# Moving weight splitting between the stages of a cross-attention and routed feed-forward kernel

## What was changed

The fill's order holds for steps below 5 instead of below 3: TensorE transposes a new tile before the scores, and VectorE now writes the low row before the maxima in all of these steps, where before it did so in step 0 alone. ScalarE's work of the fill is cut into pieces that are placed one by one. The high and low parts of five experts' `w1`/`w3` are made as ten half pieces in the attention steps 29 to 36; the low parts of the last three, and those of `w2`, are spread one per shared step, and the table operations lie in three gaps between unit steps instead of two. GpSimd's sums take quads 5, 7 and 6 first, each as four operations of 256 columns.

```diff
         LAG = 4
-        FILL = 3
+        FILL = 5
...
         pe_steps = {("U", 2, 0): 0, ("U", 4, 0): 1, ("U", 7, 0): 2}
-        act_steps = {("U", 2, 0): 0, ("U", 4, 1): 1, ("U", 7, 1): 2}
+        row_steps = {("U", 2, 0): 0, ("U", 4, 0): 1, ("U", 7, 0): 2}
+        exp_steps = {("U", 4, 1): (0, 0), ("U", 5, 0): (0, 1), ("U", 7, 1): (1, 0)}
         dve_steps = {("U", 3, 0): 0, ("U", 4, 0): 1, ("U", 7, 0): 2}
+
+        high_at = {29: (0,), 30: (1,), 31: (2,), 32: (3,), 33: (4, 5), 34: (6, 7), 35: (8, 9)}
+        low_at = {30: (0,), 32: (1,), 33: (2, 3), 34: (4, 5, 6, 7), 35: (8,), 36: (9,)}
...
             return 1 + [k == kind and a <= j < a + n for k, a, n in w_plan].index(True)
+
+        early_quads = [NA // QUAD, NT // QUAD - 1] + list(range(NA // QUAD + 1, NT // QUAD - 1))
+        sum_order = early_quads + [q for q in range(NT // QUAD) if q not in early_quads]
+
+        def summed(q):
+
+            return sum_order.index(q) + 1
...
                 sp.wait_ge(shared_row_out[m], 16 * len(range(m, NA, YRING)))
-            for q in range(NT // QUAD):
+            for q in sum_order:
                 b, j = divmod(q * QUAD, TPB)
...
                 if q < NA // QUAD:
-                    sp.wait_ge(both_ok, q + 1)
+                    sp.wait_ge(both_ok, summed(q))
                 else:
...
                     gather(u + ahead)
-            for q in range(NT // QUAD):
-                both = [sums[:, i, q, :, :].rearrange("p a d -> p (a d)") for i in range(2)]
+            for q in sum_order:
                 pool.wait_ge(sums_in[q], 32)
-                pool.tensor_tensor(both[0], both[0], both[1], ALU.add).then_inc(both_ok, 1)
+                for i in range(QUAD):
+                    row, other = (sums[:, n, q, i, :] for n in range(2))
+                    last = pool.tensor_tensor(row, row, other, ALU.add)
+                last.then_inc(both_ok, 1)
...
                 act.activation(xTh[:, t % 2, :], ps[:, 0, 0:D], ACT.Copy).then_inc(xTh_ok, 1)
+
+            def exp_heads(t, first, end):
+                p = t % 2
+                wait(act, nmax_ok, t + 1)
+                wait(act, inv_ok, t - 1)
+                wait(act, PT_ok, 2 * t - 2)
+                for h in range(first, end):
+                    act.activation(prob[:, p, h * NK:(h + 1) * NK], ps[:, s_bank(p) + h // 8, h % 8 * NK:(h % 8 + 1) * NK],
+                                   ACT.Exp, bias=nmax[:, p, h - HS:h - HS + 1], scale=SCALE,
+                                   accum_out=hsum[:, p, h:h + 1])
+
+            def exp_rest(t):
+                p = t % 2
+                wait(act, sub_ok, t + 1)
+                act.activation(prob[:, p, 0:HS * NK], prob[:, p, 0:HS * NK], ACT.Exp, scale=SCALE).then_inc(exp_ok, 1)
...
                 t = s
-                if has(t, NT):
+                if has(t, NT) and t != 3:
                     high_row(t)
...
                 if has(t, NT):
-                    p = (par + 1) % 2
-                    wait(act, nmax_ok, t + 1)
-                    wait(act, inv_ok, t - 1)
-                    wait(act, PT_ok, 2 * t - 2)
-                    for h in range(HS, HEADS):
-                        act.activation(prob[:, p, h * NK:(h + 1) * NK], ps[:, s_bank(p) + h // 8, h % 8 * NK:(h % 8 + 1) * NK],
-                                       ACT.Exp, bias=nmax[:, p, h - HS:h - HS + 1], scale=SCALE,
-                                       accum_out=hsum[:, p, h:h + 1])
-                    wait(act, sub_ok, t + 1)
-                    act.activation(prob[:, p, 0:HS * NK], prob[:, p, 0:HS * NK], ACT.Exp, scale=SCALE).then_inc(exp_ok, 1)
+                    exp_heads(t, HS, HEADS)
+                    exp_rest(t)
...
                 bank = ps[:, plan_bank[c], :]
-                if (kind, j, i) in act_steps:
-                    s = act_steps[kind, j, i]
-                    tile_step(s, s % 2)
+                if (kind, j, i) in row_steps:
+                    s = row_steps[kind, j, i]
+                    if s > 0:
+                        normed(s + 1)
+                    high_row(s)
+                if (kind, j, i) in exp_steps:
+                    t, half = exp_steps[kind, j, i]
+                    exp_heads(t, *((HS, HS + 4) if half == 0 else (HS + 4, HEADS)))
+                    if half == 1:
+                        exp_rest(t)
                 if kind == "C":
...
                     leave(c, Uh[:, 2 * i:2 * i + 2, j, :], bank.rearrange("p (b d) -> p b d", b=2)).then_inc(pre_act, 1)
+            high_row(3)
+            exp_heads(1, HS + 4, HEADS)
+            exp_rest(1)
             act.wait_ge(pre_pe, NPRE)
...
                 tile_step(s, par)
-                if 33 <= s < 33 + EARLY13:
-                    high13(s - 33)
+                for n in high_at.get(s, ()):
+                    high13(n // KD, n % KD)
                 if s == 9:
...
-            def high13(e):
+            def high13(e, k):
                 act.wait_ge(raw13_in[e], 32)
...
                     act.wait_ge(eid_ok, 1)
-                for k in range(KD):
-                    act.activation(w13h[:, e, k, :], w13_raw[:, e, k, :], ACT.Copy).then_inc(w13_hi, 1)
+                act.activation(w13h[:, e, k, :], w13_raw[:, e, k, :], ACT.Copy).then_inc(w13_hi, 1)
...
                     high2(2 * s - 1)
-                if isinstance(s, int) and 5 <= s < 5 + E - EARLY13:
-                    high13(s - 5 + EARLY13)
+                if isinstance(s, int) and 8 <= s < 8 + E - EARLY13:
+                    high13(s - 8 + EARLY13, 0)
+                    high13(s - 8 + EARLY13, 1)
...
-                for part in (low_rows, maxima) if s == 0 else (maxima, low_rows):
+                for part in (low_rows, maxima) if s < FILL else (maxima, low_rows):
                     part()
...
                               chosen[:, :, :], gv[:, :, 0:n], rank[:, :, :])
-                if s >= 35:
-                    low13(s - 35)
-
-            def low13(e):
-                for k in range(KD):
-                    wait(dve, w13_hi, KD * e + k + 1)
-                    last = dve.tensor_tensor(w13l[:, e, k, :], w13_raw[:, e, k, :], f32(w13h[:, e, k, :]), ALU.subtract)
-                last.then_inc(w_lo, 1)
+                for n in low_at.get(s, ()):
+                    low13(n // KD, n % KD)
+
+            def low13(e, k):
+                wait(dve, w13_hi, KD * e + k + 1)
+                dve.tensor_tensor(w13l[:, e, k, :], w13_raw[:, e, k, :], f32(w13h[:, e, k, :]), ALU.subtract).then_inc(w_lo, 1)
...
+            unit_low_at = {15: (10,), 16: (11,), 17: (12,), 18: (13,), 19: (14, 15)}
             dve.wait_ge(small_in, 80)
...
                     row = sums[:, 0, NT // QUAD - 1, t - RD, :]
-                    dve.wait_ge(both_ok, NT // QUAD)
+                    dve.wait_ge(both_ok, summed(NT // QUAD - 1))
                     dve.wait_ge(Y_ok, t + 1)
...
                     dve.tensor_tensor(hid[:, p, 0:H], uv[:, 0, :], uv[:, 1, :], ALU.mult).then_inc(z_ok, 1)
-                if isinstance(s, int) and 5 <= s < 5 + E:
-                    low2(s - 5)
-                if isinstance(s, int) and 5 + E <= s < 5 + E + E - 3:
-                    low13(s - 5 - E + 3)
+                if isinstance(s, int) and 7 <= s < 7 + E:
+                    low2(s - 7)
+                if isinstance(s, int) and s in unit_low_at:
+                    for n in unit_low_at[s]:
+                        low13(n // KD, n % KD)
                 q = s - NALL + NT // QUAD - 2 if isinstance(s, int) else -1
...
                     row = sums[:, 0, q, :, :].rearrange("p a d -> p (a d)")
-                    dve.wait_ge(both_ok, q + 1)
+                    dve.wait_ge(both_ok, summed(q))
                     dve.wait_ge(z_row_ok, z0 + QUAD)
...
             link(dve.tensor_reduce(ends, upto_tiles[:, :, :], AX.X, ALU.add))
+            unit_step(4, 4)
             link(dve.tensor_tensor(passed8[:, :, :], unit_no[:, :].unsqueeze(2).to_broadcast([P, NU, E]),
...
             link(dve.tensor_reduce(passed, passed8[:, :, :], AX.X, ALU.add))
-            unit_step(4, 4)
+            unit_step(5, 5)
             link(dve.tensor_tensor(begin8[:, :, :], passed8[:, :, :], tiles.unsqueeze(1).to_broadcast([P, NU, E]), ALU.mult))
             link(dve.tensor_reduce(begun, begin8[:, :, :], AX.X, ALU.add))
+            unit_step(6, 6)
             link(dve.tensor_tensor(local, unit_no[:, :], begun, ALU.subtract))
...
                                      in1=step_experts[:, 4:4 + NU], op0=ALU.mult, op1=ALU.add).then_inc(eid_ok, 1)
-            unit_steps(dve, unit_step, begun=5)
+            unit_steps(dve, unit_step, begun=7)
...
                         pe.wait_ge(eid_ok, 1)
-                        pe.wait_ge(w_lo, 2 * E)
+                        pe.wait_ge(w_lo, (1 + KD) * E)
                     both = pe.value_load(step_experts[0:1, bass.ds(s - R0, 1)], min_val=0, max_val=E * E - 1)
...
                 if is_routed(s - 4, routed):
```

## The program it belongs to

```python
x = x + xattn(layernorm(x), ctx, Wq, Wk, Wv, Wo, bo)
x = x + ffn(layernorm(x), ...)

def xattn(x, context, Wq, Wk, Wv, Wo, bo):
    q, k, v = x @ Wq, context @ Wk, context @ Wv      # 16 heads of 64
    attn = softmax(einsum('bqhd,bkhd->bhqk', q, k) * scale)
    return einsum('bhqk,bkhd->bqhd', attn, v) @ Wo + bo

def ffn(xf, ...):
    scores = softmax(xf @ gate_w.T)
    _, idx = top_k(scores + gate_b, 2)
    rw = zeros.at[rows, idx].add(take(scores, idx))
    h = silu((xf @ w1[e] + b1[e]) * (xf @ w3[e] + b3[e]))      # H = 352
    y = sum_e rw[e] * (h @ w2[e] + b2[e])
    z = silu((xf @ sw1 + sb1) * (xf @ sw3 + sb3)) @ sw2 + sb2  # the shared expert
    return y + z
```

## The kernel as it stood

| what | value |
|---|---|
| median of 3 runs | 707.52 us |
| profiled execution | 707.94 us, span 706.2 us |
| TensorE (PE) busy | 660.5 us (94%) |
| VectorE (DVE) busy | 530.5 us (75%) |
| GpSimd (POOL) busy | 426.9 us (60%) |
| ScalarE (ACT) busy | 391.6 us (55%) |
| HBM traffic | 111 GB/s over the span |

### Its profile

How to read it: one execution, slowest core, us unless ns; L and a number is a source line. 1 busy time by engine, 2 the same in 40 slices (tenths; PEclk the granted TensorE clock), 3 DMA queues, 4 the chain that set the end, 5 groups by cost and what they waited for, 6 DMA issues and landing times.

```text
span 706.2 us, 16787 instructions
## 1 busy us (share of the span) xinstructions
PE 660.5 (94%) x4658; PEld 620.0 (88%) x4659; DVE 530.5 (75%) x1072; ACT 391.6 (55%) x1245; POOL 426.9 (60%) x495
## 2 busy tenths in 40 slices
PE   7977999999999999947999999999999999999976
PEld 7875998889898888847898999999999999999966
DVE  4876887888888987768999666666666666666796
ACT  5965778777777677655643444444444444444432
POOL 5724545754488777653564077767777777775281
PEclk9998999999999999968999999999999999999999
DMA  8201363255447886529422144444444444455694
GB/s 240 48 9 30 105 211 98 87 170 164 124 119 158 164 137 137 132 67 195 74 64 76 40 68 73 75 75 74 68 74 71 71 73 74 74 104 91 177 412 172
DMA packets 77044, 79.03 MB, mean 112 GB/s; under 512 B 21738, under 2 KB 70228, under 8 KB 76980
## 3 DMA queue, kind: packets, MB, share of 16 engines
q1 hardware_dynamic: 56932, 53.66, 29.4%
q0 software_dynamic: 15760, 18.96, 16.0%
q10 hardware_dynamic: 4288, 5.64, 2.3%
HBM read 47.22 MB, written 31.01 MB: 111 GB/s over the span
## 4 chain that ended last, share of the span: by engine, by line
PE 57%; DMA 11%; SPq 9%; issue 7%; DVE 6%; ACT 6%; POOL 3%; ACTq 0%; DVEq 0%; POOLq 0%
PE ps L1299 46%; DMA slots_scratch<-record,slot 7%; SPq L568 5%; SPq L569 4%; PE ps L1364 3%; PE ps L1508 3%; ACT prob L833 2%; DMA xin<-in_x 2%; PE ps L1500 2%; PE ps L1345 1%; POOL slots_scratch L708 1%; PE ps L1330 1%; DVE hmax L1078 1%; DMA xrow<-xn_scratch,slots 1%; PE ps L1403 1%
## 5 line engine op out<-in xcount | busy, mean ns | idle before, releaser
L765 POOL DMA_INDIRECT acc_scratch<-yrow,slots x71 | 113.0, 1591 | 76.5 <-ACT yrow L953 56.4
L953 ACT ACTIVATE yrow<-ps,slots 128x256 f32<-128x256 f32 x71 | 33.7, 475 | 147.7 <-PE ps L1299 147.7
L1299 PE MATMUL ps<-AU,pTh 128*128 128x256 f32 x512 | 101.3, 290 | 0.0
L1299 PE MATMUL ps<-AU,xTh 128*128 128x512 f32 x256 | 96.2, 420 | 4.6 <-DVE xTl L1093 4.6
L1225 DVE TENSOR_TENSOR uv<-ps,b 128x704 f32<-128x704 f32 x71 | 63.3, 892 | 47.2 <-PE ps L1299 47.2
L1299 PE MATMUL ps<-w13h,uxTh 128*128 x284 | 97.7, 344 | 0.0
L1299 PE MATMUL ps<-w13h,uxTl 128*128 x284 | 91.6, 322 | 0.0
L1299 PE MATMUL ps<-w13l,uxTh 128*128 x284 | 91.3, 322 | 0.0
L708 POOL DMA_INDIRECT slots_scratch<-record,slot x64 | 65.7, 1026 | 39.0 <-DMA slots_scratch<-record,slot 26.8
L758 POOL DMA_INDIRECT xrow<-xn_scratch,slots x71 | 70.5, 993 | 26.7 <-issue 20.1
L1299 PEld LDWEIGHTS ps<-AU,pTh 128*128 128x128 f32 x512 | 82.3, 191 | 0.0
(11 more groups left out here) (239 smaller groups left out, 1966.3 us busy)
## 6 DMA issues: line engine op xcount, KB each, us to landing
sums<-acc_scratch SPq DMA_DIRECT2D x16, 512.0 KB, 10.4
w_raw<-in_L_ffn_w SPq DMA_DIRECT2D x16, 352.0 KB, 4.5
xin<-in_x SPq DMA_DIRECT2D x32, 128.0 KB, 2.9
xres<-in_x SPq DMA_DIRECT2D x32, 128.0 KB, 3.1
acc_scratch<-x SPq DMA_DIRECT2D x32, 128.0 KB, 2.5
xn_scratch<-xn SPq DMA_DIRECT2D x32, 128.0 KB, 2.5
xn2T_scratch<-xn2T SPq DMA_DIRECT2D x32, 128.0 KB
xrow<-xn2T_scratch SPq DMA_DIRECT2D x32, 128.0 KB, 3.7
```

Source lines behind the costliest of these rows:

```text
L765: pool.indirect_dma_start(acc_dram[u % 2], bass.IndirectOffsetOnAxis(ap=slots[:, u, 0:1], axis=0), yrow[:, m % YRING, :], None, compute_op ...
L953: act.activation(yrow[:, y, :], ps[:, 6 + m % 2, 0:D], ACT.Copy, scale=slots[:, bass.ds(u, 1), 1].bitcast(F32)).then_inc(y_ok, 1)
L1299: last = pe.matmul(out, stationary(k, a), moving(k, b), start=(k == 0 and i == 0 and not begun), stop=(k == n - 1 and i == len(PARTS) - 1) ...
```

## On the chip

New time over old: 0.9903, so faster.

The kernel takes 699.96 us (median of 7 runs, 698.0 to 704.21) where the one before takes 707.58 beside it. The ratio is 0.9903 with a 95% interval of 0.9875 to 0.9931: 1.0% faster, about 6.9 us. The profiled execution took 698.92 us, its span is 697.2.

A forecast was written before the change was run, and what follows sets the result against it. TensorE, busy 660 of 706 us, was taken to bound the kernel. Gains of 3, 3, 3.5 and 3.5 us sum to 13, taken as 10.5 for overlapping or returning waits: 697 us, between 691 and 703.

The forecast's parts named there:

- The fill: Steps 3 and 4: low rows first and exponentials spread shorten TensorE's waits for low rows; some 3 us back.
- The end of attention: Steps 33 to 37: weight copies and low parts no longer stand ahead of logits and first shared row; 3 us back.
- The shared steps: VectorE limits there; four low pieces of 0.889 us leave and table operations lie one group per step; 3.5 us back.
- the routed units could start 8 us sooner: Behind the shared steps: first gather issued at 378.3 us, landing 3.3 us later, its transpose only at 390.9.
- The end: Last steps: quarter sums hold VectorE 0.6 us at most, where each 2.44 us GpSimd sum held it up; 3.5 us back.
- the new order of the sums would move nothing else on the path: Last steps: the new sum order releases the rows VectorE needs first and moves nothing else on the path.
- The slower side: Steps 30 to 33: four low pieces delay TensorE by 3.5 us, no wait shrinks: 711 us; slower by over 0.2%: 0.05.

## Review

### Why the prediction was right, and where it was not

The prediction was 697 us, between 691 and 703: four parts of 3, 3, 3.5 and 3.5 us, less 2.5 us for waits that overlap or come back as others. The kernel takes 699.96 us, a ratio of 0.9903: faster, and in the range, but two of the four parts were not what I said. In the traces the parts came to 3.4, 0.6, 3.5 and 2.0 us. The 2.5 us were not taken off for the two that fell short, so that the time still lies in the range is in part luck.

**The main cause.** TensorE, which limits the kernel, loses less time in two places of about equal weight in the traces: in the fill, which takes 45.1 us instead of 48.5 from the first tile's low row to the seventh's, and in the shared steps behind attention, which take 71.1 us instead of 74.5. With the fill alone put back the kernel has the ratio 0.9945, so some 3.0 of the 6.9 us are the fill's in the measured time. The last steps add 2.0 us. What the shared and the last steps give rests on the traces alone. Moving the experts' weight parts into attention's last steps brought 0.6 us at most in attention itself; with them alone placed as before the ratio is 0.9884, so in the measured time the move is not shown.

**The fill: right in the wait that it named, and helped by another.** VectorE made a tile's low row behind the previous tile's maxima, and TensorE's products stood for it 4.6 us, 3.4 of them in one piece; 3 us were forecast back. With the low row first and ScalarE's exponentials spread, these waits are gone, but in part they came back: TensorE's transposes now stand 2.0 and 0.7 us for low rows. What I did not count is a wait in the preparation, 2.9 us for vTl, which shrank to 0.7 with 1.1 for AU behind it. In all TensorE is idle 6.2 us of this stretch instead of 8.5. The rest of the 3.4 us is busy time, 38.9 us instead of 40.0 for the same matmuls, at a mean granted clock of 0.96 instead of 0.93; in two executions of the same new fill the busy time was 40.2 and 40.4 us, and the stretch took 46.5 and 46.3.

**The end of attention: wrong.** I expected 3 us back because the parts of the weights would leave the last steps, and four low pieces in step 34 would fall into idle time of VectorE. From attention's last low row to the first shared one it became 0.6 us shorter (36.4 to 35.9). Of the waits that I had named, the one for the first shared low row fell from 3.6 to 2.3 us and the one before the last transposes from 3.1 to 2.5, while those for xn2T, the transposed rows that ScalarE copies for the gate, stayed at 3.6 instead of 3.8. And a new one came: the four pieces did not fall into idle time. On VectorE they stand ahead of the copy of the logits, for which TensorE's next transposes wait, and TensorE lost 1.08 us there; the last tile's sum, for which TensorE's work was done at 305.5 us, started at 306.4. That is the 0.9 us by which the last sum came later than before. Behind it the lighter steps gave 1.5 us back (9.5 to 8.0 us from that sum to the first shared low row).

I had also put no price on the high pieces that ScalarE now makes in the full steps 29 to 32. One of 0.82 us stands ahead of the copy xn2T, and TensorE's wait there grew from 1.00 to 1.60 us. Behind it the kernel was granted 0.60 and 0.83 of full speed over the next 6 us, and the third-last tile's sum came 2.5 us late; but by the last tile TensorE had made this good, and in two other executions with the same high pieces the clock stayed at 1.00 behind the same wait and fell at the last tile, as it does in the kernel before. With all the parts placed as before, but the rest of the change kept, the times of the last three tiles and of the sums were those of the kernel before to 0.03 us, so it is the placement that moves them. With two pieces in step 34 instead of four nothing came sooner, but there TensorE's own product was late at a low clock, so that run does not settle what the four pieces cost.

**The shared steps: right in size, wrong about what comes next.** I forecast 3.5 us from four low pieces less and from the tables in smaller lumps, and 3.5 it was; uv, the first products of a unit, came every 5.3 us among the tables and comes every 3.8. That the sizes agree is in part chance: the stretch ends with a wait for the first gather, and in the other executions with the same shared steps it took 70.9 to 72.9 us. Up to the twentieth shared tile, ahead of that wait, 4.5 us were gained (71.2 to 66.8). With the pieces put back it was 68.9 us, so 2.1 us are the move's; the other 2.3 are left for the spread of the tables and of w2's low parts, by difference only. And I said that the routed units could start 8 us sooner, taking the first gather to stay where it was. GpSimd's gathers in the stretch from 360 to 420 us (count, min/median/max ns, first and last start), before and after:

```profile
L758 POOL DMA_INDIRECT xrow<-xn_scratch,slots x10: 944/984/1630, 378.3 to 419.1; - x10
```

```profile
L769 POOL DMA_INDIRECT xrow<-xn_scratch,slots x12: 946/985/1337, 381.3 to 419.7; - x12
```

It came 3.0 us later, because the last scatter of the records ahead of it started at 373.9 us instead of 372.6, though attention had ended sooner, and took 4.4 us to land instead of 2.7; TensorE stood 1.1 us for the gather. In the six kernels of the experiments it stood between 0.7 and 2.8 us. Unless the gather comes sooner, what else the shared steps give would be lost there.

**The end: the mechanism right, the sum not.** A whole sum of 2.44 us on GpSimd held up VectorE's operations on two SBUF operands; uxTl, the low part of a unit's rows, took 1222 ns in the mean there and 419 elsewhere. Beside quarters uxTl takes 490, and the last shared steps took 4.5 us less, where 3.5 were forecast. The Trainium skill, "SBUF — State Buffer", section "Who interferes with whom", states that a VectorE instruction with two SBUF inputs contends with a GpSimd instruction that reads SBUF, and that the port pair they share is an exclusive lock. The trace agrees: uv, which has an input in PSUM, kept 0.88 to 0.89 us beside the sums, and only operations with two SBUF inputs grew, as uxTl and hid, the product of uv's two halves.

What failed is the step that the new order of the sums would move nothing else on the path. The quarters cost GpSimd 27.4 us instead of 19.5, so its last sum ends at 689 us and the order decides who waits. With the quarters in the old order VectorE stood 4.69 us for the last quad; in the new order the stores of three quads and the last rows pile up behind quad 4, and the span ends 4.8 us behind the last row instead of 2.4. With only the stores put in the order in which their sums come ready it ended 2.4 us behind again; the measured time, 699.67 us at a ratio of 0.9875, does not show the difference beyond its interval. From the last routed unit to the end the kernel before took 61.1 us, the changed one 59.1, whole sums in the new order 62.1, quarters in the old order 62.5: neither half of that change gained anything alone (about 1 us of the 62.1 is a last product at half the clock), and the two together kept 2.0 us of the 4.5.

**The slower side** that I priced at 711 us, pieces in the full steps 30 to 33 delaying attention by 3.5 us with no wait shrinking, came true in kind but small: 0.4 us in the last three tiles, and 2.5 us at the third-last tile's sum, made good by the last tile.

### What to carry to other kernels

An engine that is 75% busy still has an order: work put into its gaps must not stand ahead of the copy that the limiting engine waits for next. Before two executions are compared for this, compare TensorE's granted clock in the stretch: here it differed between executions of the same code. When an operation is cut up to let another engine in, add up what the pieces cost the engine that runs them, and order its results, and the stores behind them, by who needs them first.

### What the runs showed of the hardware

In attention's step 24 VectorE waits for the load of the next input tile while weights stream in, and how long differs from execution to execution: 0.9 us (before), 0.9, 1.1, 1.4 (after), 1.8, 2.2, 2.5 and 2.6 us in eight profiled executions. That tile's step is longer by the same amount, from 8.4 us to 10.1, with the same code in that step. So this wait accounts for up to 1.7 us of the scatter between executions.

TensorE's last product ran at a granted clock of 0.50 in four of the eight profiled executions and at 1.00 in the others, and took about 1 us longer (2.29 against 1.34 us): the last row can come that much later with no change in its work.

The same wait was not followed by the same clock. After stretches of 3 us in which TensorE was busy 1.40 and 1.42 us, behind waits of 1.60 and 1.58 us for the same copy, the next 3 us were granted 0.60 in one execution and 1.00 in another.

GpSimd and VectorE slow each other both ways: a quarter sum took 0.72 us at the least and 1.70 at the most, VectorE's adding of a quad's sums and shared results 1.75 us beside quarters instead of 1.22, and GpSimd's one-column nm of the layer norm 0.93 and 1.31 us beside VectorE's low parts instead of 0.26.
